# Order of two vector-engine steps in the fused quantize and gate/up stage of a two-layer FFN kernel

## The edit

In VectorE's program, in every odd step m from 3 to 19, `low_inter` of the pair of chunks finished in the step before is issued ahead of `quantize(m + 2)` instead of behind it. In step 21 there is no `quantize`, so nothing moves there. No instruction is added or removed, and no wait is altered.

```diff
             for m in range(1, 4):
                 product(m - 1, (m - 1) % 2, (m - 1) // 2, (m - 1) // 2 % 2)
+                if m == 3:
+                    low_inter(0, 0)
                 if m > 1:
                     quantize(m + 2, m % 2, m // 2 + 1)
-                if m == 3:
-                    low_inter(0, 0)
                 if m % 2 == 0:
                     turn_b(m // 2)
                 turn_a(m + 1, (m + 1) % 2)
@@ in v.Fori(1, 4), for c in range(4): m = 4 * i + c @@
                     product(m - 1, (c - 1) % 2, 2 * i + (c - 1) // 2, (c - 1) // 2 % 2)
-                    quantize(m + 2, c % 2, 2 * i + c // 2 + 1)
                     if c % 2 == 1:
                         low_inter(2 * i + (c - 3) // 2, (c - 3) // 2 % 2)
+                    quantize(m + 2, c % 2, 2 * i + c // 2 + 1)
                     if c % 2 == 0:
                         turn_b(2 * i + c // 2)
                     turn_a(m + 1, (c + 1) % 2)
             for m in range(16, IC + 1):
                 product(m - 1, (m - 1) % 2, (m - 1) // 2, (m - 1) // 2 % 2)
+                if m % 2 == 1:
+                    low_inter((m - 3) // 2, (m - 3) // 2 % 2)
                 if m < IC - 2:
                     quantize(m + 2, m % 2, m // 2 + 1, last=(m == IC - 3))
-                if m % 2 == 1:
-                    low_inter((m - 3) // 2, (m - 3) // 2 % 2)
```

## What the kernel has to compute

```python
def _bitlinear(x, w):
    scale = jnp.mean(jnp.abs(w))
    q = jnp.round(jnp.clip(w / (scale + EPS), -1.0, 1.0))
    deq = q * scale
    return x @ deq.T
gate = _bitlinear(hidden_states, w_gate)      # w_gate, w_up: (2752, 1024)
up = _bitlinear(hidden_states, w_up)          # 2048 tokens of 1024
inter = gate * up
out = _bitlinear(inter, w_down)               # w_down: (1024, 2752)
```

## Where the time went without the edit

| | |
|---|---|
| time, median of 3 runs | 1409.25 us (1409.05 to 1410.26) |
| the profiled execution: its own time, its span | 1409.25 us, 1407.6 us |
| PE (TensorE matmul) busy | 1334.0 us, 95% of the span |
| DVE (VectorE) busy | 751.1 us, 53% |
| ACT (ScalarE) busy | 369.7 us, 26% |
| POOL (GpSimd) busy | 157.3 us, 11% |
| stage of the change | about 530 to 730 us of the span |
| PE, DVE, ACT busy in 20 us from 640 us on | 20.00, 16.90, 16.39 us |
| granted TensorE clock there | 1.00 |

### Its profile

The page is one execution under the profiler, slowest core; times in us unless marked ns, Lnnn a source line. Parts: engine busy times, 40 slices in busy tenths (PEclk is TensorE's granted clock), DMA queues, the critical chain, the costliest instruction groups (busy, mean ns, idle before and its releaser), DMA issues.

```text
span 1407.6 us, 24508 instructions
## 1 busy us (share of the span) xinstructions
PE 1334.0 (95%) x8864; PEld 853.6 (61%) x8865; DVE 751.1 (53%) x1159; ACT 369.7 (26%) x401; POOL 157.3 (11%) x115
## 2 busy tenths in 40 slices
PE   5889899969999997999999999999999999999998
PEld 5874444434454444555544688854788844888843
DVE  4568555434255545888866255574355572455521
ACT  2433344100111135788831011120011110111100
POOL 3200000000111000000000033320133210122310
PEclk8999999979999998999999999999999999999999
DMA  8744999978997925999964643454644444643354
GB/s 203 166 135 180 351 410 416 302 205 226 307 271 247 271 91 169 357 363 356 336 232 185 222 149 148 157 199 149 217 157 156 146 183 175 218 155 139 133 204 142
DMA packets 174336, 310.67 MB, mean 221 GB/s; under 512 B 99360, under 2 KB 131360, under 8 KB 166464
## 3 DMA queue, kind: packets, MB, share of 16 engines
q1 hardware_dynamic: 158352, 254.04, 55.4%
q10 hardware_dynamic: 11440, 32.69, 6.2%
q0 software_dynamic: 4480, 23.07, 4.8%
HBM read 220.78 MB, written 68.03 MB: 205 GB/s over the span
## 4 chain that ended last, share of the span: by engine, by line
PE 81%; issue 5%; DMA 4%; DVE 4%; SPq 2%; ACT 2%; POOL 1%; POOLq 0%; ACTq 0%; DVEq 0%
PE pair L968 26%; PE pair L1005 15%; PE pair L842 12%; PE pair L760 11%; PE pair L932 9%; DMA region_q<-wb_scratch 2%; PE pair L657 2%; PE pair L888 2%; PE pair L727 1%; PE pair L715 1%; PE pair L767 1%; DMA region_q<-in_x 1%; SPq L444 1%; DMA region_q<-in_L_ffn_w_down 1%; DVE stat L1607 1%
## 5 line engine op out<-in xcount | busy, mean ns | idle before, releaser
L968 PE MATMUL pair<-act_t,region_q 128*128 128x256 f16 x3696 | 404.1, 273 | 0.0
L968 PEld LDWEIGHTS pair<-act_t,region_q 128*128 128x128 f16 x3696 | 361.5, 98 | 42.9 <-DMA region_q<-wa_scratch 0.6
L1005 PE MATMUL pair<-region_q,region_w 128*128 128x512 f16 x1232 | 267.6, 379 | 4.9 <-DMA region_q<-wb_scratch 4.5
L1005 PEld LDWEIGHTS pair<-region_q,region_w 128*128 128x128 f16 x1232 | 120.1, 98 | 151.1 <-DMA region_q<-wb_scratch 6.0
L642 POOL TENSOR_TENSOR region_w<-region_q,region_w 128x1792 f32 (+1 forms) x33 | 118.3, 3586 | 739.4 <-ACT region_w L1225 739.4
L842 PE MATMUL pair<-region_w,act_t 128*128 x816 | 178.9, 379 | 4.3 <-issue 2.5
L760 PE MATMUL pair<-region_w,act_t 128*128 128x512 f16 x768 | 173.6, 384 | 0.0
L932 PE MATMUL pair<-act_t,region_q 128*128 128x512 f16 x704 | 157.9, 383 | 0.0
L842 PEld LDWEIGHTS pair<-region_w,act_t 128*128 x816 | 79.8, 98 | 97.4 <-issue 5.1
L760 PEld LDWEIGHTS pair<-region_w,act_t 128*128 (+1 forms) x768 | 75.9, 99 | 89.1 <-issue 3.9
L1231 ACT ACTIVATE region_q<-pair 128x512 f32<-128x512 f32 x33 | 19.7, 597 | 401.9 <-PE pair L968 401.9
(11 more groups left out here) (185 smaller groups left out, 1020.8 us busy)
## 6 DMA issues: line engine op xcount, KB each, us to landing
region_q<-wa_scratch SPq DMA_DIRECT2D x33, 1792.0 KB, 7.3
region_q<-wb_scratch SPq DMA_DIRECT2D x28, 1408.0 KB, 6.0
region_q<-in_L_cond_weight SPq DMA_DIRECT2D x40, 512.0 KB, 9.0
w1s_scratch<-region_q ACTq DMA_DIRECT2D x40, 512.0 KB, 7.9
wa_scratch<-region_q SPq DMA_DIRECT2D x22, 896.0 KB, 6.1
region_q<-in_x SPq DMA_DIRECT2D x64, 256.0 KB, 4.6
region_w<-in_L_ffn_w_gate SPq DMA_DIRECT2D x16, 688.0 KB, 5.9
wb_scratch<-region_q SPq DMA_DIRECT2D x11, 896.0 KB, 4.1
```

What stands on the lines that cost most here:

```text
L968: mm = pe.matmul(bank(s_bank, b)[:, (1 - h) * HALF:(2 - h) * HALF], ring_a[s][:, h, o_a, k], moving[a], start=(opens and h == 1 and k == 0 ...
L1005: mm = pe.matmul(bank(s_bank, b), iop[:, a, p, o_a, tp * P:(tp + 1) * P], ring_b[r][:, p], start=(opens and p == 0 and a == 0), stop=(not ...
```

## Expected

TensorE was taken to bound the stage. Eight odd-step stalls of 1.15 us (9.2 us) plus 1.7 us in step 19 gave 10.9 us of loss, 1420.1 us; the stated forecast was 1420.0 us, between 1416.0 and 1423.5 us.

## Timing with the edit

| | before | after |
|---|---|---|
| time, median of 4 runs each | 1409.15 us | 1419.86 us (1419.40 to 1420.14) |
| the profiled execution: its time, its span | 1409.25, 1407.6 us | 1420.04, 1418.4 us |
| PE busy | 1334.0 us | 1335.4 us |
| DVE busy | 751.1 us | 751.9 us |
| ACT busy | 369.7 us | 370.7 us |

The account below looks back on a forecast made before the run.

Parts of the forecast that it names:

- What bounds the stage: Changed stage: TensorE is busy without a gap in all changed steps but the last, with 16.5 us per two chunks.
- The slack of the chain: Odd steps, clips to TensorE's next transposes: ScalarE's copy can come 0.8 us later before TensorE waits.
- The stall of a step: Odd steps 3 to 17: TensorE stalls 1.94 - 0.8 = 1.15 us in each of eight, 9.2 us in all.
- The delay: Odd steps: the 2.02 us instruction ahead of the clips moves ScalarE's roundings and copy by 1.94 us, allowing for overlap.
- The last changed step: Step 19: TensorE already waits for the copy; 1.94 us less 0.27 us of VectorE idle adds 1.7 us.
- The clock: TensorE: the stalls should not lower its clock, which stayed at 1.00 through the 2.00 us wait; no cost added.
- The sum: Whole kernel: 9.2 us in eight odd steps and 1.7 us in step 19 make 10.9 us of loss, 1420.1 us.
- Nothing given back: Up to the down projection: the earlier remainder has no waiting reader and the last remainder doesn't move, so no gain.
- The other side: TensorE's waits: 2 us of slack absorbs all, 1409.3 us; chances 0.02 faster, 0.05 within 0.2%.

## Looking back

### Why the prediction was right, and where its terms were off

The prediction was 1420.0 us, from a sum of 10.9 us of loss; measured were 1419.86 us against 1409.15 us, 10.7 us more. The main cause is the one that it named. A VectorE instruction of 2.02 us (`low_inter`, L1659), put ahead of the clips of the next weights (`quantize`, L1642), delays ScalarE's roundings and, behind them in ScalarE's order, its copy of the transposed down tile; TensorE, the bottleneck, waits for that copy. With the move kept and only the copy issued ahead of the roundings, the eight full-rate steps took 131.94 us, against 140.05 us with the change alone and 131.95 us before it, and the kernel took 1409.31 us.

- **What bounds the stage.** TensorE, without a gap but in the last changed step. That held: its transposes started every 8.25 us before; after, they came 9.21 to 9.30 us behind the last ones in the odd steps, and still 8.25 or 8.26 us in the even ones.
- **The slack of the chain.** The prediction said that ScalarE's copy could come 0.8 us later before TensorE would wait for it. With three sevenths of the remainder ahead of the clips, the copy came 0.86 us later and TensorE kept its full rate; with all of it the copy came 1.86 us later in the middle of the stage (8.16 against 6.30 us behind the transposes) and TensorE lost 1.0 us a step. The slack is 0.88 us.
- **The stall of a step.** Predicted 1.15 us, measured 1.01 us on average (8.10 us in eight steps, predicted 9.2). Both terms were off by under 0.1 us. The delay, predicted at 1.94 us, was 1.93 or 1.94 us in four of the eight steps and 1.86 us in the other four. In one of these, VectorE came to this point 1.53 us behind the transposes (640.17 - 638.64), where it was 1.60 us before the change (636.79 - 635.19). And the copy's start lay 1.06 us ahead of the transposes, not 1.15.
- **The last changed step.** Predicted 1.7 us, measured 1.84 us. It had no slack, as TensorE already waited 2.00 us there. But one part of this term was wrong: it was 1.94 us of delay less 0.27 us in which VectorE had been idle. That idle time did not go; the changed kernel has the same 0.27 us behind the moved instruction. With the move made in the last step alone the step grew by 1.92 us, the whole delay.
- **The clock.** This step failed. The prediction said that the clock would not fall, because it stayed at 1.00 through the 2.00 us wait before. But the change made that very wait longer, 3.85 us, and the granted clock was 0.57 in the 4 us around the transposes behind it: they took 2.72 us instead of 1.50 us, and the way from there to the down projection 1.32 us more. With the move made in the last step alone, without any stall ahead, it was the same: 3.94 us idle, clock 0.57, 2.72 us. A row at 2.00 us of idle was read as if it told of a longer one. The kernel before has such a longer one too: where the stage begins, the transposes stand behind 7.72 us of idle and take 2.74 us at a granted clock of 0.50.
- **The sum.** By the trace it is 8.10 + 1.84 + 1.32 = 11.26 us, against 9.2 + 1.7 + 0 = 10.9 us. The stalls were priced 1.1 us too high and the clock 1.3 us too low, and that these two nearly cancel is luck. The total is thus closer than its terms.
- **Nothing given back.** The prediction said that nothing reads the earlier result of the moved instruction in time to gain by it. That held: the down projection starts 10.63 us later, in a span that is 10.8 us longer.
- **The other side.** The case against a slower kernel was a slack of 2 us that absorbs the whole move, at 1409.3 us. The slack was 0.88 us in the eight steps and none in the last.

Why was 1 us of stall to be had at all from a reorder of an engine that is busy 53% of the span? In the stage VectorE is busy for 16.90 of 20 us, and what counts is what stands ahead of the clips in its order. With the move kept and the clips done in the order in which ScalarE rounds them, its roundings started 0.84 us behind the first clip's start instead of 1.57 us, and the kernel took 1413.26 us.

TensorE's clock has a rule in the Trainium skill, TensorE: Matmul & The Clock Gate, in the section Part 1: The HAM clock gate: a TensorE that idles falls to 1.2 GHz, and one kept busy runs at 2.4 GHz. By that rule, the trace agrees: behind 3.85 us of idle the transposes took 2.72 us and the granted clock was 0.57, while those of the kernel before, behind 2.00 us, took 1.50 us at 1.00.

### What to carry to other kernels

When an instruction is moved on an engine that has idle time, follow what stands behind it to the bottleneck engine, through the program order of each engine on the way, and compare the delay with the slack at the end: here 1.86 us against 0.88 us, so 1.0 us a step. A copy that the bottleneck waits for should not stand behind work that waits for a third engine; issued ahead, it fills a wait that is there anyway. When a change lengthens an idle stretch of TensorE, price the clock behind the new length and not the old one. The Trainium skill, Perfetto Trace Analysis, section Optimization Strategies, puts the aim so: when the matmul engine idles, optimize the engines that block the critical path; here a move on ScalarE (the copy ahead of the roundings) and one on VectorE (the clips in the order of the roundings) did that, with 8.1 us and 5.8 us of the loss regained in the eight steps.

### What the runs showed of the hardware

The clock fell after single idle stretches that are not much longer than one that left it alone. Idle stretches of 2.00 us (the kernel before) and 1.90 us (the change with the copy ahead of the roundings) were followed by a granted clock of 1.00. Those of 2.82 us (the clips in the order of the roundings), 2.85 us (three sevenths of the remainder ahead), 3.85 us (the change) and 3.94 us (the move in the last step alone) were followed by 0.57 to 0.65, as a mean of the 4 us that hold the transposes, at a cost of 1.3 to 1.7 us on the way to the down projection. No run has an idle stretch between 2.00 and 2.82 us here. With the smallest move this was more than the added wait itself: three sevenths of the remainder cost 0.83 us of wait and 1.68 us behind it.

```profile
711.28 1.94 PE L888 MATMUL pair<-ident,region_q 128*128 128x128 f16 x24 [2.85 <-ACT region_q L1204]
```

```profile
711.00:715.00 4.00, 3.72 (x29) 2.50 (x30) 3.11 (x8) 3.79 (x6) 0.00 (x0) 0.65 0.02 4
```

These two lines are the timeline and the windows of the kernel with three sevenths of the remainder ahead. Its transposes were slow only in part, and the low clock ran on into the products. Behind nearly the same idle time (2.82 us), all transposes of the kernel with the reordered clips were slow (2.72 us). So the length of the idle stretch alone does not fix when the clock falls.

The kernel before shows the low clock at the start of the stage, where the granted clock was 0.50 from 558 to 562 us:

```profile
558.36 2.74 PE L888 MATMUL pair<-ident,region_q 128*128 128x128 f16 x24 [7.72 <-ACT region_q L1204]
```

A short stall costs a little more than its idle time. In the changed kernel TensorE's idle time was 0.81 or 0.89 us a step, but the period grew by 0.96 or 1.05 us. Before, the weight load of the transposes started 0.21 us ahead of their first matmul; behind a stall both start together, here at 647.86 us:

```profile
647.86 1.34 PEld L888 LDWEIGHTS pair<-ident,region_q 128*128 128x128 f16 x24 [1.30 <-ACT region_q L1204]
```

That the lost head start of the weight load makes up the 0.15 us was not tried.
